# Source and target rows of an edge summed by the fetch of the second, and half as many transposes

**Trace summary.** How to read it: one execution, slowest core, us unless ns; L and a number is a source line. 1 busy time by engine, 2 the same in 40 slices (tenths; PEclk the granted TensorE clock), 3 DMA queues, 4 the chain that set the end, 5 groups by cost and what they waited for, 6 DMA issues and landing times.

```text
span 601.1 us, 7057 instructions
## 1 busy us (share of the span) xinstructions
PE 513.4 (85%) x2545; PEld 419.0 (70%) x2545; DVE 447.9 (75%) x679; ACT 368.1 (61%) x378; POOL 208.6 (35%) x165
## 2 busy tenths in 40 slices
PE   4875653598999999999999999999996769999995
PEld 2643543486887787787787778778784547888884
DVE  7977600659989788878978887987885587677575
ACT  1624400659979878887987987798765521443340
POOL 2317545746256436534733753500033010000001
PEclk9978585889999999999999999999997978999999
DMA  8901046544134224223322522402400954665210
GB/s 250 245 0 35 1 155 195 150 130 122 36 123 135 64 82 140 83 82 114 107 85 88 139 71 78 133 0 67 161 1 23 297 173 101 218 204 195 88 52 36
DMA packets 38861, 66.98 MB, mean 111 GB/s; under 512 B 11252, under 2 KB 19704, under 8 KB 38840
## 3 DMA queue, kind: packets, MB, share of 16 engines
q0 software_dynamic: 10240, 33.56, 19.0%
q1 hardware_dynamic: 28600, 33.13, 17.9%
HBM read 65.11 MB, written 1.57 MB: 111 GB/s over the span
## 4 chain that ended last, share of the span: by engine, by line
PE 30%; DVE 26%; ACT 24%; issue 13%; POOL 3%; DMA 2%; DVEq 0%; ACTq 0%; SPq 0%; POOLq 0%
PE pg L1010 7%; DVE pre L1258 6%; ACT t L563 5%; ACT t L565 5%; ACT t L561 4%; PE pb L986 4%; DVE t L1227 4%; ACT h_hi L572 4%; PE pa L986 4%; DVE m_lo L1249 3%; POOL edge_rows L432 3%; PE pc L856 3%; ACT m_hi L579 3%; ACT t L541 2%; DVE t L1221 2%
## 5 line engine op out<-in xcount | busy, mean ns | idle before, releaser
L432 POOL DMA_INDIRECT edge_rows<-xs_rows,idx_rows x64 | 86.4, 1350 | 133.3 <-PE pa L834 100.8
L856 PE MATMUL pc<-w_hi,h_hi 128*128 128x512 f32 x232 | 91.8, 396 | 3.0 <-DVE pre L1258 3.0
L856 PE MATMUL pc<-w_hi,h_lo 128*128 128x512 f32 x232 | 90.3, 389 | 0.0
L856 PE MATMUL pc<-w_lo,h_hi 128*128 128x512 f32 x232 | 90.3, 389 | 0.0
L432 POOL DMA_INDIRECT edge_rows<-xd_rows,idx_rows x64 | 76.9, 1202 | 19.5 <-issue 19.2
L1217 DVE TENSOR_SCALAR t<-t 128x1024 f32<-128x1024 f32 x64 | 44.3, 693 | 41.7 <-ACT t L541 41.1
L563 ACT ACTIVATE t<-t 128x1024 f32<-128x1024 f32 x64 | 67.5, 1054 | 5.9 <-DVE t L1221 5.0
L565 ACT ACTIVATE t<-t 128x1024 f32<-128x1024 f32 x64 | 67.9, 1060 | 2.0
L868 PE MATMUL pg<-m_hi,ohd 128*128 128x512 f32 x128 | 53.3, 416 | 17.1 <-DVE m_lo L1249 17.0
L541 ACT ACTIVATE t<-pre 128x1024 f32<-128x1024 f32 x32 | 33.9, 1061 | 54.8 <-DVE pre L1258 54.8
L1227 DVE SCALAR_TENSOR_TENSOR t<-t,pre 128x1024 f32<-128x1024 f32 x32 | 39.2, 1225 | 27.2 <-ACT t L565 27.2
(11 more groups left out here) (274 smaller groups left out, 1162.4 us busy)
## 6 DMA issues: line engine op xcount, KB each, us to landing
fw_raw<-in_L_ffn_W_dram SPq DMA_DIRECT2D x16, 1024.0 KB, 7.5
w_sb<-in_L_gnn_W_dram SPq DMA_DIRECT2D x2, 2048.0 KB, 10.5
ea_raw<-in_edge_attr_dram SPq DMA_DIRECT2D x4, 512.0 KB, 7.6
fb_rows<-in_L_ffn_b_dram SPq DMA_DIRECT2D x8, 256.0 KB, 5.9
w_sb<-in_L_gnn_weight_dram SPq DMA_DIRECT2D x1, 1024.0 KB, 8.5
w_raw<-in_L_gnn_W_dram SPq DMA_DIRECT2D x1, 1024.0 KB, 7.9
edge_rows<-xs_rows,idx_rows POOLq DMA_INDIRECT x64, 3.8
edge_rows<-xd_rows,idx_rows POOLq DMA_INDIRECT x64, 3.6
```

The source lines that it names most:

```text
L432: pool.indirect_dma_start(edge_rows[:, s % 2, which, t, :], None, (xs_rows, xd_rows)[which][:, :], bass.IndirectOffsetOnAxis(idx_rows[:, w ...
L856: last = pe.matmul(dest[:, j, :], a[:, parity, k, at], b[:, k, :], start=n == 0, stop=n == 3 * DC - 1)
```

**Old kernel.**

| | before |
|---|---|
| time, median of 3 runs | 604.53 us (602.23 to 606.77) |
| the profiled execution, its own time | 603.38 us |
| the profiled execution, its span | 601.1 us |
| TensorE matmul busy, 255 to 383 us | 121.19 us of 128 |
| VectorE busy, same stretch | 107.94 us |
| ScalarE busy, same stretch | 107.41 us |
| GpSimd busy, same stretch | 64.78 us |
| granted TensorE clock, same stretch | 1.00 |
| median from issue to landing, source fetch / target fetch | 3.8 / 3.6 us |
| mean GpSimd time for one fetch issued, source / target | 1350 / 1202 ns |

**Computes.**

```python
edge_feat = jnp.concatenate([x[src], x[dst], edge_attr], axis=-1)
h = mish(edge_feat @ W1 + b1)
messages = mish(h @ W2 + b2)
agg = jax.ops.segment_sum(messages, dst, num_segments=x.shape[0])
u = mish(jnp.concatenate([x, agg], axis=-1) @ W3 + b3)
out = u @ W4 + b4
```

**Modification.** The target fetch adds to the source rows that already lie in `edge_rows`, once those have landed. `edge_rows` loses one of its dimensions. TensorE transposes the sums, 16 blocks per step where it transposed 32. The buffer that overlays `edge_rows` (`w2_raw`) is moved, and 8 KB per partition are kept for it.

```diff
--- before.py
+++ after.py
@@ -85,7 +85,8 @@
         xs = sb("xs", [P, NC, D], F32)
         xd = sb("xd", [P, NC, D], F32)
         rows_at = cursor[0]
-        edge_rows = sb("edge_rows", [P, 2, 2, TPS, D], F32)
+        edge_rows = sb("edge_rows", [P, 2, TPS, D], F32)
+        cursor[0] += DC * D * 4
         ohd_at = cursor[0]
         ohd = sb("ohd", [P, 2, TPS, N], F32R)
         b2_rows = sb("b2_rows", [P, D], F32)
@@ -146,7 +147,7 @@
         oh_s = nc.alloc_sbuf_tensor_at("oh_s", [P, 2, CT, N], BF16, offset=rows_at)
         oh_d = nc.alloc_sbuf_tensor_at("oh_d", [P, 2, CT, N], BF16, offset=rows_at + 2 * CT * N * 2)
         ea_hl = nc.alloc_sbuf_tensor_at("ea_hl", [P, 2, AT, 2, EA], F32R, offset=ohd_at)
-        w2_raw = nc.alloc_sbuf_tensor_at("w2_raw", [P, DC, D], F32, offset=rows_at + 3 * DC * D * 4)
+        w2_raw = nc.alloc_sbuf_tensor_at("w2_raw", [P, DC, D], F32, offset=rows_at + 2 * TPS * D * 4)
         ea_raw = nc.alloc_sbuf_tensor_at("ea_raw", [P, 2, 2 * AT, EA], F32, offset=xs_at)
 
 
@@ -263,6 +264,7 @@
 
         idx_rows_ready, xs_stored, xd_stored, ohd_ready, agg_done = map(sem, (
             "idx_rows_ready", "xs_stored", "xd_stored", "ohd_ready", "agg_done"))
+        src_rows = (sem("src_rows_even"), sem("src_rows_odd"))
         both_rows = (sem("both_rows_even"), sem("both_rows_odd"))
         l1 = {k: sem("l1_" + k) for k in ("psum", "exp", "cap", "square", "ln", "r", "y", "hi", "lo")}
         l2 = {k: sem("l2_" + k) for k in ("psum", "pre", "exp", "cap", "square", "ln", "r", "y", "hi", "lo")}
@@ -424,13 +426,21 @@
             pool.tensor_tensor(w2_lo[:, :, :], w2_raw[:, :, :], w2_hi[:, :, :].bitcast(F32), ALU.subtract).then_inc(w_lo_ready, 1)
 
 
-            def gather(s, which):
+            def src_gather(s):
                 if s >= 2:
 
                     pool.wait_ge(l1["psum"], 2 * s - 2)
                 for t in range(TPS):
-                    pool.indirect_dma_start(edge_rows[:, s % 2, which, t, :], None, (xs_rows, xd_rows)[which][:, :],
-                                            bass.IndirectOffsetOnAxis(idx_rows[:, which, s * TPS + t:s * TPS + t + 1], 0)).then_inc(both_rows[s % 2], 16)
+                    pool.indirect_dma_start(edge_rows[:, s % 2, t, :], None, xs_rows[:, :],
+                                            bass.IndirectOffsetOnAxis(idx_rows[:, 0, s * TPS + t:s * TPS + t + 1], 0)).then_inc(src_rows[s % 2], 16)
+
+            def dst_gather(s):
+
+                pool.wait_ge(src_rows[s % 2], 16 * TPS * (s // 2 + 1))
+                for t in range(TPS):
+                    pool.indirect_dma_start(edge_rows[:, s % 2, t, :], None, xd_rows[:, :],
+                                            bass.IndirectOffsetOnAxis(idx_rows[:, 1, s * TPS + t:s * TPS + t + 1], 0),
+                                            compute_op=ALU.add).then_inc(both_rows[s % 2], 16)
 
             pool.wait_ge(idx_rows_ready, 1)
 
@@ -438,14 +448,14 @@
             pool.wait_ge(counted, NT // CT)
             pool.wait_ge(w_lo_ready, 2)
             pool.wait_ge(xs_stored, 16 * NC)
-            gather(0, 0)
-            gather(1, 0)
+            src_gather(0)
+            src_gather(1)
             pool.wait_ge(xd_stored, 16 * NC)
-            gather(0, 1)
-            gather(1, 1)
+            dst_gather(0)
+            dst_gather(1)
             for s in range(2, NS):
-                for which in range(2):
-                    gather(s, which)
+                src_gather(s)
+                dst_gather(s)
 
 
             pool.wait_ge(wu_hi_ready, 1)
@@ -828,11 +838,10 @@
                         pe.matmul(dest, w[:, cols], both_parts, start=w is w1c_hi, stop=False)
                     if half == 0 and j == 0:
 
-                        pe.wait_ge(both_rows[parity], 16 * TPS * (s - parity) + 32 * TPS)
-                    for which in range(2):
-                        for t in range(TPS):
-                            last = pe.matmul(dest[:, t * P:(t + 1) * P], edge_rows[:, parity, which, t, cols], ident[:, :], start=False,
-                                             stop=which == 1 and t == TPS - 1, is_transpose=True)
+                        pe.wait_ge(both_rows[parity], 8 * TPS * (s - parity) + 16 * TPS)
+                    for t in range(TPS):
+                        last = pe.matmul(dest[:, t * P:(t + 1) * P], edge_rows[:, parity, t, cols], ident[:, :], start=False,
+                                         stop=t == TPS - 1, is_transpose=True)
                 last.then_inc(l1["psum"], 1)
 
             def layer2(s, parity, half, first=False, final=False):
```

**Outcome.** New time over old: 1.0186, so slower.

The changed kernel takes 615.76 us (median of 4 runs, 615.10 to 615.96) where the kernel before takes 604.38 us. The ratio is 1.0186, with a 95% interval of 1.0146 to 1.0225: 11.4 us slower. The span of the profiled execution grows from 601.1 to 613.8 us.

The account below looks back on a forecast made before the run. The mish of the two layers, on ScalarE and VectorE, was taken to set the pace. Terms at the loop's start, -4 + 2.5 + 2 = +0.5 us, meant no change: 604.5 us, range 599 to 611 us.

Parts of the forecast that it names:

- Adding costs 1 us in each of two fetches: Start of the edge loop: reading the rows added to costs an estimated 1 us for each of two awaited fetches.
- The slower side named in the prediction: Start of the edge loop: adding fetches cost twice a plain one, losing some 8 us, about 612 us; slower by over 1%: 0.21.
- A shorter TensorE only waits longer: Middle of the edge loop: about 1.6 us less TensorE work per step, off the chain, so almost nothing reaches the end.
- Shorter transposes gain 4 us at the start: Start of the edge loop: transposes are slow and on the chain; eight groups lose 0.5 to 1 us each, 4 us gained.
- Waiting for the source rows adds 2.5 us: Fetch for step 2: target fetch issues only once source rows land, 3.65 us instead of about 1.2 us, adding 2.5 us.
- Later fetches have slack: Fetches after the loop's start: they have nearly two steps of slack, and the added wait fits into it.

**Why the prediction was wrong.**

**Main cause.** The kernel is 11.4 us slower because the fetch that adds is slow just where TensorE has nothing else to do: with adding taken out and everything else of the change kept (the source rows then overwritten), the time is 605.37 us instead of 615.76. With adding in the first three steps alone it is 613.46 us, with adding in all but these 607.22 us. At the start of the edge loop two sets of rows are waited for, one after the other, and each came over 3 us later. For the first set four issues by GpSimd took 1.85 us each in place of 1.25, and the last landed 5.49 us after its issue in place of 3.73.

The forecast was 604.5 us, added up at the start of the loop as 4 us gained by shorter transposes, 2.5 us lost by waiting for the source rows and 2 us lost by adding, with nothing for the steady steps. The rows of the profiled executions up to the first bias addition of layer 2 give 3.6 us gained, 3.3 us lost and 7.0 us lost, with 0.2 us of small differences: 7.0 us lost, as measured.

**Adding costs 1 us in each of two fetches, 2 us in all: this is the step that failed.** It cost about 7 us at the start. From the first target issue to TensorE's start took 11.1 us in place of 7.4 us in the kernel before, and 7.5 us with plain fetches in the changed order. From TensorE's end with the first set to the rows of step 2 took 19.7 us in place of 16.4 us with plain fetches; 0.6 us of these 3.3 are one slower plain issue of source rows, which no run ties to the adding. The estimate had no row behind it. It had room for a landing that grew by 1.4 to 1.8 us, but not for the issue, which grew by 0.6 us and stands three times in a row ahead of the last one. The slower side named in the prediction, adding fetches at twice the price, some 8 us lost at the start and 612 us in all, is near what happened; the 615.76 us lie above it because a loss in the steady steps came on top.

**A shorter TensorE only waits longer, so halving the transposes changes nothing in the steady steps: the second step that failed.** Halved transposes alone, with plain fetches, measured 603.76 us against 603.89, a ratio of 1.0001 (0.9977 to 1.0025). That the whole comes to nothing is luck, as it is a balance. In the profiled executions the start gained 1.1 us, the part from step 15 on 1.5 us, and the 13 steps from step 2 lost 3.7 us, a span of 602.2 against 601.1 us. In the changed kernel these 13 steps lost 4.9 us. TensorE, waiting up to 2.9 us where it had waited 1.2, was granted less than its full clock in some steps (0.51 over 6.5 us in a stretch of the changed kernel), and came onto the chain; a step with the same wait and the full clock behind it took 21.3 us, as before. With 16 transposes of zeros put beside the 16 of the changed kernel, the clock was 1.00 and all these steps took 21.2 to 21.4 us again. The prediction treated an engine's idle time as free. What decides after which wait the clock falls stays open.

**Shorter transposes gain 4 us at the start: near enough.** In the changed kernel TensorE was 1.9 us shorter with the first set of rows (5.0 in place of 7.0 us) and 1.7 us with the second (2.8 in place of 4.5 us), 3.6 us in all, in six groups on the chain and not eight. This much was partly luck, as it hung on the clock granted with the first set. With halved transposes alone the clock was 0.52 there (0.64 in the changed kernel, 0.72 before), TensorE was 2.5 us shorter in all, and only 1.1 us of it reached the first bias addition (128.4 against 129.5 us), as the plain fetches brought the rows 1.4 us later in that execution; why they did is not shown.

**Waiting for the source rows adds 2.5 us: right.** With plain fetches in the changed order the stretch from TensorE's end with the first set to the rows of step 2 took 16.4 us, in place of 13.1 us in the kernel before and 14.0 us in the one with halved transposes alone. The time is 1.6 us longer than that of the latter by the medians.

**Later fetches have slack: right.** In none of the kernels does TensorE wait for a fetch in the six steps from 255 us, and in the changed kernel GpSimd was still idle for 21.9 us of these 128 us in waits for TensorE (50.4 us before).

**What to carry to other kernels.**

Before an operation with no row in the profile replaces one that is overlapped, find where the pipeline is still empty: there its whole issue and latency count, as often as it comes in series. Here that was 7 us for two sets of rows, while the same dearer fetch in 13 steady steps cost some 0.7 to 2 us, which is within the noise. And work taken off an engine that is not the bottleneck is not free of consequence: with longer waits TensorE was granted a lower clock in some steps and was back on the chain, so some 1.6 us of work saved per step came out as a loss of 0.3 us per step with halved transposes alone. Look at the granted clock of the steady stretch beside the time.

**What the runs showed of the hardware that was not expected.**

- An adding indirect fetch of 128 rows of 2 KB takes GpSimd at least 1.53 us to issue, where a plain one takes 0.94 us at the least, though the plain source fetches of the changed kernel have a median of 1.52 us. It has 64 more packets than a plain one: 14336 in the queue with 64 adding fetches, 10240 with none, 11008 with 12 of them and 13568 with 52.
- After equal waits TensorE's granted clock sometimes fell to the lower of its two levels and sometimes did not. In the changed kernel the matmuls behind a wait of 2.95 us were 0.43 us apart at 261.52 us and 0.23 us apart at 306.04 us, and behind a shorter wait, 2.04 us at 349.38 us, they were 0.43 us apart again. Two of the full steps from step 2 on took 22.0 us, two 22.1 us and one 23.1 us, the others 21.3 or 21.4 us. Which step is hit differs from one kernel to the next.
